# Row tiles of TensorE for the first filter and the constant rows, source indices turned on TensorE, and copies of the stream moved within a quad

## The chip, the cores and the metric

The kernel runs on one core of a Trainium2 chip. The time is the device time of one execution in microseconds. The engines of the core are TensorE (PE), VectorE (DVE), ScalarE (ACT), GpSimd (POOL) and SyncE (SP); PEld is TensorE's loading of weights.

## What is computed

A residual step of a graph network on 100000 atoms with 256 features and 25000 edges. With `h = relu(layernorm(x))` and `ssp(v) = softplus(v) - log 2`:

```python
def gnn(x, rbf, dist_cut, idx_i, idx_j, W_in2f, Wf1, bf1, Wf2, bf2, Wo1, bo1, Wo2, bo2):
    h = x @ W_in2f
    Wij = (ssp(rbf @ Wf1 + bf1) @ Wf2 + bf2) * dist_cut
    x_ij = h[idx_j] * Wij
    m = segment_sum(x_ij, idx_i, num_segments=n_atoms)
    m = ssp(m @ Wo1 + bo1) @ Wo2 + bo2
    return x + m

h = maximum(layernorm(x), 0)
return x + gnn(h, edge_attr_64, edge_weight1, src, dst, ...)
```

All is float32. `src` (the segment to add to) and `dst` (the row to gather) are random, sorted by `dst`; `edge_attr_64` has 64 features for each edge.

## The kernel before

The output of most atoms needs no edge: it is `x + h` plus one constant row (`lone_row`, the value of the output layers for a zero sum). So the kernel streams all of `x` through and adds, at its end, the difference for the atoms that have edges.

**Three stages.** The first counts the sources with one-hot matmuls and builds a table from atom to slot. The second is a loop over 49 quads: a quad `q` is 512 edges, in four tiles of 128, and two groups of 1024 stream rows. The third walks over the summed rows, 512 at a time, applies the output layers and adds the rows to the output.

**A quad in the loop.** The stream part is taken in four quarters, `b = 0..3`, of 512 rows each. ScalarE writes `relu` of the normed rows to `hs` (`norm_stream`). For quarters 0, 1 and 2 (`TENSOR_HALVES`) TensorE prepares `x + lone_row` in PSUM (`copy_x(q, b)`, lines 592 and 594): for each of two banks of `ps_u` a float32 matmul of 512 columns with the identity and a bf16 one with `lone_parts`, the constant row split into three bf16 parts in partitions 0, 1 and 2, the other rows being zero. VectorE then adds `ps_u` to `hs` (`combine`, line 892). All three copies use the same `ps_u`, so each waits for the add of the one ahead (`half_summed`). Quarter 3 is added on VectorE alone (lines 895 and 898).

The edge part runs a quad behind in its second half. In the order of one pass of TensorE's loop:

1. `ps_h` gets the projection of quad `q - 1` (line 605; waits for `h_t`, which ScalarE copies from the transposes at line 493);
2. copy 0 of quad `q`;
3. `ps_f` gets filter 2 of quad `q - 1` (lines 615 and 618; 615 adds a constant row from `filt_parts`, split in the same way);
4. `ps_a` gets filter 1 of quad `q` (line 626): two matmuls of 64 rows (the edge features) and 512 columns;
5. copy 1;
6. eight transposes of the normed gathered rows of quad `q` (line 635);
7. copy 2;
8. the merge of quad `q - 1` (lines 646 to 648): messages of one source within a pair of tiles are summed by a matmul with the 0/1 matrix `equal`.

ScalarE takes Exp of filter 1 (line 481), VectorE caps it (916), ScalarE takes Ln (486), norms the fourth quarter of the stream, and copies `h_t`; VectorE makes `soft` from `ps_a` and the logarithm (923). VectorE makes `equal` and `cover` (`find_equal`, line 859) by comparing a tile's sources, one in each partition (`src_f`), with the sources of the pair along the free axis. These come from `src_row`, which SyncE fills by loading one row of 512 indices into all 128 partitions (`load_row`, line 266). `message` (882) multiplies `ps_f` by the projected rows, `find_rows` picks the places to add to, and GpSimd adds the merged rows to `segment_sums` with accumulating DMAs, each pair of them waiting for the landing of the pair ahead.

**What sets the order.** Each engine has its own list, written out by hand, and semaphores join them. A wait at the head of an engine's list holds everything behind it. SyncE's list in a quad is: store of a group, load of a group, the edge features (after `filt1_done`), the row of sources (after `covered`, given by `find_equal`), store, load.

Of the kernel before, what the change touches and what calls it, by code (L numbers as in the profile page):

```python
# [6 lines left out]
P = 128  # L7
ATOMS, EDGES, F, R = 100000, 25000, 256, 64
KC = F // P
JT = 4  # L10
# [26 lines left out]
TENSOR_HALVES = (0, 1, 2)  # L37
assert GROUPS == 2 * QUADS and LOW * HIGH > ATOMS and SUM_ROWS == P * ZERO_STEPS * ZERO_A and HC <= P


def build(nc, x, src_cols, src_rows, dst_cols, attr_t, weight_cols, w_in, wf1, bf1, wf2, bf2, wo1, bo1, wo2, bo2, out):
# [3 lines left out]
    with ctx:  # L45
# [19 lines left out]
        attr = sb("attr", [R, 2, QE])  # L65
        src_row = sb("src_row", [P, 2, QE], i32)
# [15 lines left out]
        wf1_s = sb("wf1_s", [R, F])  # L82
# [18 lines left out]
        lone_sum = sb("lone_sum", [P, F])  # L101
        lone_parts = sb("lone_parts", [P, 2, F], bf16)
# [65 lines left out]
        row_loaded = sems("row_loaded", 2)  # L168
# [71 lines left out]

        def group_rows(dram, g):
            base = g * GR - OVERLAP if g else 0
            return dram[base:base + GR, :].rearrange("(p a) f -> p a f", a=GA)
# [11 lines left out]
        def _(sp):  # L255
# [6 lines left out]
            def load_attr(q):  # L262
                sp.dma_start(attr[:, q % 2], attr_t[:, q * QE:(q + 1) * QE]).then_inc(attr_loaded[q % 2], 16)

            def load_row(q):
                sp.dma_start(src_row[:, q % 2], src_rows[q:q + 1, :].partition_broadcast(P)
                             ).then_inc(row_loaded[q % 2], 16)
# [14 lines left out]
            load(3, wf1_s[:, :], wf1)  # L282
            for q in range(2):
                load_attr(q)
                load_row(q)
# [17 lines left out]
            for q in range(QUADS):  # L303
                for h in range(2):
# [7 lines left out]
                    if h == 0:  # L312
                        if q + 2 < QUADS:
                            sp.wait_ge(filt1_done, q + 1)
                            load_attr(q + 2)
                        if 0 < q < QUADS - 1:
                            sp.wait_ge(covered, q)
                            load_row(q + 1)
# [94 lines left out]
        def _(act):  # L413
# [54 lines left out]
            for q in range(QUADS):  # L468
# [11 lines left out]
                for k in range(KC):  # L480
                    ins = act.activation(soft[:, k], ps_a[:, k], ACT.Exp, bias=bf1_c[:, k:k + 1])  # L481
# [55 lines left out]
        def _(pe):  # L537
# [43 lines left out]
            for n in (3, 4, 6):  # L581
                pe.wait_ge(weights_in[n], 16)

            def copy_x(q, b):
# [12 lines left out]
            for q in range(QUADS + 1):  # L597
                s = q % 2
                back, front = q > 0, q < QUADS
                if back:  # L600
                    pe.wait_ge(h_t_ready, q)
                    rows = ps_h[:, :, :].rearrange("p k (a f) -> p (k a) f", f=F)
                    for j in range(JT):
                        for k in range(KC):
                            ins = pe.matmul(rows[:, j], h_t[:, k, bass.ts(j, P)], w_in_s[:, k],  # L605
                                            start=(k == 0), stop=(k == KC - 1))
                    ins.then_inc(proj_done, 1)
                if front:
                    copy_x(q, 0)
                if back:  # L610
                    pe.wait_ge(soft_ready, q)
                    if q > 1:
                        pe.wait_ge(rows_ready, 2 * q - 2)
                    for w in range(KC):
                        pe.matmul(ps_f[:, w], all_ones[:, :], flat(filt_parts[:, :, :]), start=True, stop=False)  # L615
                        for j in (2 * w, 2 * w + 1):
                            for k in range(KC):
                                ins = pe.matmul(ps_f[:, w, bass.ts(j % 2, F)], soft[:, k, bass.ts(j, P)], wf2_s[:, k],  # L618
                                                start=False, stop=(j % 2 == 1 and k == KC - 1))
                    ins.then_inc(filt2_done, 1)  # L620
                if front:
                    if q == 0:
                        pe.wait_ge(slots_made, 1)
                    pe.wait_ge(attr_loaded[s], 16 * (q // 2 + 1))
                    for c in range(KC):
                        ins = pe.matmul(ps_a[:, c], wf1_s[:, bass.ts(c, P)], attr[:, s], start=True, stop=True)  # L626
                    ins.then_inc(filt1_done, 1)
                    copy_x(q, 1)
                if back:
                    pe.wait_ge(proj_ready, q)  # L630
                if front:
                    pe.wait_ge(edges_normed, q + 1)
                    for k in range(KC):
                        for j in range(JT):
                            ins = pe.transpose(ps_h[:, k, bass.ts(j, P)], h_rows[:, j, bass.ts(k, P)], ident[:, :])
                    ins.then_inc(transposed, 1)
                if front:
                    copy_x(q, 2)
                if back:
                    pe.wait_ge(covered, q)  # L640
                    pe.wait_ge(msg_ready, q)
                    e = equal[:, (q - 1) % EN]
# [391 lines left out]
```

## Time and profile before

| | us |
|---|---|
| median of three runs | 1549.46 |
| lowest and highest | 1547.04, 1549.57 |
| the profiled execution, its own time | 1548.94 |
| its span in the profile | 1547.2 |
| busy in the span: TensorE / VectorE / ScalarE / GpSimd | 1438.7 / 1189.1 / 951.0 / 1063.0 |
| mean granted clock of TensorE | 0.979 |

The span is the time from the first to the last instruction; 1.7 us of the execution lie around it. Busy times overlap between engines. A float32 matmul stands in the trace as two passes, each with a weight load of its own, so a line's count there is twice the number in the code. The duration of a pass has a fixed tail that overlaps the next pass; what a pass costs in a stream is the distance from its start to the next start.

### The profile page before, as it was taken

The page shows a single profiled execution, that of the slowest core. Times are in us where ns is not written, and L with a number is a line of the kernel's source. Part 1 is how long each engine was busy: PE and PEld are TensorE (multiplying, and loading weights), DVE is VectorE, ACT ScalarE, POOL GpSimd, SP SyncE. Part 2 cuts the span into 40 slices and gives each one's busy share as a digit, 9 for nine tenths or more (in the row PEclk, how much of TensorE's full clock was granted, in tenths as well). Part 3 has the DMA queues.
Part 4 walks back from the last instruction along what each step waited for, and adds up shares of the span by engine and source line. Part 5 has one row for each costly group of instructions (what it writes and reads, how often), then busy time and mean ns, then how long its engine had stood idle before and what let it go on. Part 6 is the DMA issues. An engine that isn't in the chain of part 4 may idle for free.

```text
span 1547.2 us, 19405 instructions
## 1 busy us (share of the span) xinstructions
PE 1438.7 (93%) x5665; PEld 927.4 (60%) x5715; DVE 1189.1 (77%) x3280; ACT 951.0 (61%) x1865; POOL 1063.0 (69%) x804
## 2 busy tenths in 40 slices
PE   7688999999999999999999999999859999999994
PEld 2224666666666666666666666666536666666663
DVE  8998998999999999999999999999515554444442
ACT  0105778788777888778787777878524444444441
POOL 6001677777777777777777777676518878888886
PEclk9889999999999999999999999999979999999997
DMA  9994899999999999999999999998537887777775
GB/s 304 341 313 151 275 274 288 287 285 273 284 277 280 284 271 282 281 279 288 288 282 275 283 276 284 276 278 273 126 98 138 139 138 136 139 138 138 138 111 58
DMA packets 147625, 360.83 MB, mean 233 GB/s; under 512 B 21728, under 2 KB 100352, under 8 KB 122432
## 3 DMA queue, kind: packets, MB, share of 16 engines
q1 hardware_dynamic: 75392, 281.57, 53.6%
q0 software_dynamic: 72128, 78.02, 30.8%
q8 instruction: 46, 0.75, 0.2%
q14 instruction: 59, 0.48, 0.1%
HBM read 175.99 MB, written 183.53 MB: 232 GB/s over the span
## 4 chain that ended last, share of the span: by engine, by line
PE 60%; POOL 17%; DVE 11%; issue 9%; DMA 2%; ACT 1%; SPq 0%; DVEq 0%; POOLq 0%; ACTq 0%
PE ps_u L592 18%; POOL out_rows L407 17%; PE ps_h L605 11%; PE ps_f L618 11%; PE ps_a L626 6%; DVE hs L892 4%; PE ps_u L594 3%; PE ps_f L648 3%; PE ps_f L647 3%; PE ps_f L646 3%; DVE high_hot L773 3%; DVE low_hot L772 2%; PE ps_f L615 1%; DMA segment_sums<-row_now,add_idx 1%; PE ps_a L549 1%
## 5 line engine op out<-in xcount | busy, mean ns | idle before, releaser
L380 POOL DMA_INDIRECT segment_sums<-row_now,add_idx x196 | 319.9, 1632 | 169.1 <-DMA segment_sums<-row_now,add_idx 93.8
L444 ACT ACTIVATE hs<-xs,shift,rstd 128x256 f32<-128x256 f32 x784 | 404.5, 590 | 0.0
L407 POOL DMA_INDIRECT out_rows<-xg,out_idx x196 | 315.6, 1610 | 93.0 <-issue 64.5
L592 PE MATMUL ps_u<-xs,ident 128*128 128x512 f32 x588 | 309.0, 607 | 32.9 <-DVE hs L892 30.3
L370 POOL DMA_INDIRECT look_now<-slot_table,look_idx x196 | 222.8, 1136 | 153.2 <-DMA slot_table<-slots_i 93.8
L719 DVE BATCH_NORM_STATS2 stats<-xs 128x6 f32<-128x256 f32 x784 | 265.0, 411 | 0.0
L362 POOL DMA_INDIRECT xg<-in_x,dst_i x196 | 198.8, 1015 | 59.6 <-issue 54.4
L892 DVE TENSOR_TENSOR hs<-hs,ps_u 128x1024 f32<-128x1024 f32 x147 | 178.4, 1214 | 61.8 <-PE ps_u L594 58.7
L618 PE MATMUL ps_f<-wf_s,soft 128*128 128x256 f32 x784 | 185.2, 379 | 0.1
L592 PEld LDWEIGHTS ps_u<-xs,ident 128*128 128x128 f32 x588 | 103.6, 189 | 132.8 <-issue 126.5
L962 DVE TENSOR_SCALAR xs<-xs 128x1024 f32<-128x1024 f32 x49 | 36.3, 740 | 189.5 <-ACT xs L515 189.5
L677 PE MATMUL ps_u<-wo_s,xs 128*128 128x256 f32 x784 | 179.1, 382 | 2.4 <-DVE xg L979 2.4
L605 PE MATMUL ps_h<-w_in_s,h_t 128*128 128x256 f32 x784 | 179.0, 382 | 2.3 <-ACT h_t L493 2.3
L618 PEld LDWEIGHTS ps_f<-wf_s,soft 128*128 128x128 f32 x784 | 149.0, 190 | 29.3
L605 PEld LDWEIGHTS ps_h<-w_in_s,h_t 128*128 128x128 f32 x784 | 149.8, 191 | 24.0 <-ACT h_t L493 3.2
L677 PEld LDWEIGHTS ps_u<-wo_s,xs 128*128 128x128 f32 x784 | 146.3, 192 | 21.5 <-issue 3.2
L433 ACT ACTIVATE h_rows<-xg,shift,rstd 128x256 f32<-128x256 f32 x196 | 101.7, 589 | 66.3 <-DVE shift L766 66.3
L481 ACT ACTIVATE soft<-ps_a,bf_c 128x512 f32<-128x512 f32 x98 | 62.1, 684 | 94.9 <-PE ps_a L626 94.9
L515 ACT ACTIVATE xs<-ps_a,bo_c 128x512 f32<-128x512 f32 x50 | 31.7, 684 | 115.4 <-PE ps_a L666 115.4
L549 PE MATMUL ps_a<-high_hot,low_hot 128*128 128x392 f16 x392 | 85.8, 347 | 14.8 <-DVE high_hot L773 14.8
L626 PE MATMUL ps_a<-attr,wf_s 64*128 64x512 f32 x196 | 97.1, 615 | 0.0
L515 ACT ACTIVATE xs<-ps_h,bo_c 128x512 f32<-128x512 f32 x48 | 30.4, 684 | 107.7 <-PE ps_h L666 107.7
(128 smaller groups left out, 2201.9 us busy)
## 6 DMA issues: line engine op xcount, KB each, us to landing
xs<-in_x SPq DMA_DIRECT2D x98, 1024.0 KB, 7.9
out_rows<-hs SPq DMA_DIRECT2D x98, 1024.0 KB, 5.0
segment_sums<-zeros SPq DMA_DIRECT2D x5, 5280.0 KB, 38.4
row_now<-segment_sums SPq DMA_DIRECT2D x49, 528.0 KB, 3.9
src_row<-in_src_rows SPq DMA_DIRECT2D x49, 256.0 KB, 8.7
attr<-in_attr_t SPq DMA_DIRECT2D x49, 128.0 KB, 8.3
xg<-in_x,dst_i POOLq DMA_INDIRECT x196, 3.0
look_now<-slot_table,look_idx POOLq DMA_INDIRECT x196, 5.2
```

The lines of the kernel that those rows point to most:

```text
L362: pool.indirect_dma_start(xg[:, q % XG, j], None, x[:, :], at(dst_i[:, c:c + 1])).then_inc(gathered[q % XG], 16)
L370: pool.indirect_dma_start(look_now[:, q % 4, j:j + 1], None, table[:, :], at(look_idx[:, c:c + 1])).then_inc(looked[q % 4], 16)
L380: pool.indirect_dma_start(sums[:, :], at(add_idx[:, q % RN, j:j + 1]), row_now[:, q % RN, j], None, compute_op=ALU.add).then_inc(added, 16)
L407: pool.indirect_dma_start(out[:, :], at(out_idx[:, q % 4, j:j + 1]), f_out_rows[:, q % 4, j], None, compute_op=ALU.add).then_inc(out_added ...
L444: ins = act.activation(hs[:, g % HS, a], xs[:, g % XS, a], ACT.Relu, bias=shift[:, q % 2, c:c + 1], scale=rstd[:, q % 2, c:c + 1])
L592: pe.matmul(ps_u[:, k], ident[:, :], xs[:, g % XS, a0 + 2 * k:a0 + 2 * k + 2] .rearrange("p a f -> p (a f)"), start=True, stop=False)
L605: ins = pe.matmul(rows[:, j], h_t[:, k, bass.ts(j, P)], w_in_s[:, k], start=(k == 0), stop=(k == KC - 1))
L618: ins = pe.matmul(ps_f[:, w, bass.ts(j % 2, F)], soft[:, k, bass.ts(j, P)], wf2_s[:, k], start=False, stop=(j % 2 == 1 and k == KC - 1))
L626: ins = pe.matmul(ps_a[:, c], wf1_s[:, bass.ts(c, P)], attr[:, s], start=True, stop=True)
L677: ins = pe.matmul(rows[:, j], f_soft_rows[:, q % 2, k, bass.ts(j, P)], wo2_s[:, k], start=(k == 0), stop=(k == KC - 1))
L719: ins = dve.bn_stats(stats[:, q % 2, h * GA + a], xs[:, g % XS, a])
L892: dve.tensor_tensor(flat(out_rows), flat(out_rows), flat(ps_u[:, :, :]), ALU.add).then_inc(half_summed, 1)
```

## The change

There are three parts.

**Row tiles.** A matmul whose operands lie in 32 or 64 partitions uses a tile of so many rows of TensorE's array. The two bf16 matmuls with `all_ones` in a copy, and the two in filter 2, now take 32 partitions each, the one of bank 0 partitions 0 to 31 and the one of bank 1 partitions 32 to 63, and stand next to each other. For that the three bf16 parts of each constant row are laid into partitions 0 to 2 and 32 to 34 (`picks`). In filter 1 the edge features of the first 256 edges of a quad lie in partitions 0 to 63 and those of the second 256 in partitions 64 to 127, with `wf1` loaded into both halves; its two matmuls of 512 columns become four of 256 columns, two in each half, and `ps_a` holds the half of the edges in its bank index.

**Turned indices.** `load_row`, its DMA and the tensor `src_row` are gone. TensorE turns four columns of `src_f`, each read as 128 equal columns, with transposes into bank 0 of `ps_a` (`turn_row`), after `soft_ready` of the same quad. `find_equal` reads that bank, and filter 1 of the next quad waits for `covered`.

**Order.** Copy 2 moves behind the merge. On VectorE, `find_equal` moves from ahead of the quad's first statistics to behind the add of copy 0, and the statistics of the gathered rows move ahead of the message.

```diff
-                    ins = pe.matmul(ps_u[:, k], all_ones[:, :], flat(lone_parts[:, :, :]), start=False, stop=True)
+                for k in range(2):
+                    ins = pe.matmul(ps_u[:, k], all_ones[bass.ts(k, BAND), :], flat(lone_parts[bass.ts(k, BAND), :, :]),
+                                    start=False, stop=True)
...
+            def turn_row(q):
+                pe.wait_ge(soft_ready, q + 1)
+                for j in range(JT):
+                    c = q * JT + j
+                    ins = pe.transpose(ps_a[:, 0, bass.ts(j, P)], src_f[:, c:c + 1].broadcast_to([P, P]), ident[:, :])
+                ins.then_inc(row_turned, 1)
+
+            def filter_2(q):
+                if q:
+                    pe.wait_ge(rows_ready, 2 * q)
+                for w in range(KC):
+                    pe.matmul(ps_f[:, w], all_ones[bass.ts(w, BAND), :], flat(filt_parts[bass.ts(w, BAND), :, :]),
+                              start=True, stop=False)
...
+            def filter_1(q):
+                if q == 0:
+                    pe.wait_ge(slots_made, 1)
+                else:
+                    pe.wait_ge(covered, q)
+                pe.wait_ge(attr_loaded[q % 2], 16 * (q // 2 + 1))
+                for c in range(KC):
+                    for h in range(2):
+                        ins = pe.matmul(ps_a[:, h, bass.ts(c, QE // 2)], wf1_s[h * R:(h + 1) * R, bass.ts(c, P)],
+                                        attr[h * R:(h + 1) * R, q % 2], start=True, stop=True)
+                ins.then_inc(filt1_done, 1)
...
+            for q in range(QUADS):
+                if q:
+                    project(q - 1)
+                copy_x(q, 0)
+                if q:
+                    turn_row(q - 1)
+                    filter_2(q - 1)
+                filter_1(q)
+                copy_x(q, 1)
+                turn_edges(q)
+                if q:
+                    merge(q - 1)
+                copy_x(q, 2)
...
+            dve.tensor_tensor(picks[:, :], ident[:, 0:3], ident[:, BAND:BAND + 3], ALU.add).then_inc(setup_done, 1)
...
-                if q:
-                    find_equal(q - 1)
                 if more:
                     stream_stats(q + 1, 0)
                 combine(q, 0)
                 if q:
+                    find_equal(q - 1)
+                if more:
+                    edge_stats(q + 1)
+                if q:
                     message(q - 1)
                     find_rows(q - 1)
-                if more:
-                    edge_stats(q + 1)
                 combine(q, 1)
```

How this stands in the engines' lists, at three places. The first is TensorE from the end of copy 0 over both filters to copy 1; `xs,ident` and `lone_parts` are a copy, `filt_parts` and `wf_s,soft` filter 2, `attr,wf_s` filter 1. Before:

```order
L592 MATMUL ps_u<-xs,ident 128x512
L594 MATMUL ps_u<-lone_parts,all_ones 128x512
L615 MATMUL ps_f<-filt_parts,all_ones 128x512
L618 MATMUL ps_f<-wf_s,soft 128x256 x4
L615 MATMUL ps_f<-filt_parts,all_ones 128x512
L618 MATMUL ps_f<-wf_s,soft 128x256 x4
L626 MATMUL ps_a<-attr,wf_s 128x512 x2
L592 MATMUL ps_u<-xs,ident 128x512
L594 MATMUL ps_u<-lone_parts,all_ones 128x512
```

and with the change:

```order
L590 MATMUL ps_u<-xs,ident 128x512 x2
L593 MATMUL ps_u<-lone_parts,all_ones 128x512 x2
L610 MATMUL ps_a<-ident,src_f 128x128 x4
L617 MATMUL ps_f<-filt_parts,all_ones 128x512 x2
L622 MATMUL ps_f<-wf_s,soft 128x256 x8
L634 MATMUL ps_a<-attr,wf_s 128x256 x4
L590 MATMUL ps_u<-xs,ident 128x512 x2
L593 MATMUL ps_u<-lone_parts,all_ones 128x512 x2
L644 MATMUL ps_h<-ident,h_rows 128x128 x8
```

The four turns of `src_f` have come in ahead of filter 2, the constant rows stand in pairs, and filter 1 is four matmuls of 256 columns.

The second is TensorE from the transposes of the gathered rows (`ident,h_rows`) over the merge (`msg,equal`) to the next projection (`w_in_s,h_t`). Before:

```order
L635 MATMUL ps_h<-ident,h_rows 128x128 x8
L592 MATMUL ps_u<-xs,ident 128x512
L594 MATMUL ps_u<-lone_parts,all_ones 128x512
L592 MATMUL ps_u<-xs,ident 128x512
L594 MATMUL ps_u<-lone_parts,all_ones 128x512
L646 MATMUL ps_f<-msg,equal 128x256
L647 MATMUL ps_f<-msg,equal 128x256
L648 MATMUL ps_f<-msg,equal 128x256
L646 MATMUL ps_f<-msg,equal 128x256
L647 MATMUL ps_f<-msg,equal 128x256
L648 MATMUL ps_f<-msg,equal 128x256
L605 MATMUL ps_h<-w_in_s,h_t 128x256 x8
```

and with the change:

```order
L644 MATMUL ps_h<-ident,h_rows 128x128 x8
L654 MATMUL ps_f<-msg,equal 128x256
L655 MATMUL ps_f<-msg,equal 128x256
L656 MATMUL ps_f<-msg,equal 128x256
L654 MATMUL ps_f<-msg,equal 128x256
L655 MATMUL ps_f<-msg,equal 128x256
L656 MATMUL ps_f<-msg,equal 128x256
L590 MATMUL ps_u<-xs,ident 128x512 x2
L593 MATMUL ps_u<-lone_parts,all_ones 128x512 x2
L602 MATMUL ps_h<-w_in_s,h_t 128x256 x8
```

Copy 2 has moved from between the transposes and the merge to between the merge and the projection.

The third is VectorE from the last add of a quad's quarter 3 (`hs,lone_row`) on; `hs,ps_u` is the add of a copy, `stats<-xs` and `stats<-xg` are statistics of stream and gathered rows. Before:

```order
L898 TENSOR_TENSOR hs<-hs,lone_row 128x1024
L859 SCALAR_TENSOR_TENSOR equal,cover<-src_row,src_f,mask 128x128
L859 SCALAR_TENSOR_TENSOR equal,cover<-src_row,src_f,mask 128x256
L859 SCALAR_TENSOR_TENSOR equal,cover<-src_row,src_f,mask 128x128
L859 SCALAR_TENSOR_TENSOR equal,cover<-src_row,src_f,mask 128x256
L719 BN_STATS stats<-xs 128x6 x8
L892 TENSOR_TENSOR hs<-hs,ps_u 128x1024
L882 TENSOR_TENSOR msg<-ps_f,proj 128x1024
L869 COPY row_now<-src_f 128x4
L871 SCALAR_TENSOR_TENSOR spare<-cover,sum_trash 128x4
L875 TENSOR_TENSOR add_idx<-look_now,spare 128x4
L726 BN_STATS stats<-xg 128x6 x4
```

and with the change:

```order
L926 TENSOR_TENSOR hs<-hs,lone_row 128x1024
L745 BN_STATS stats<-xs 128x6 x8
L920 TENSOR_TENSOR hs<-hs,ps_u 128x1024
L887 SCALAR_TENSOR_TENSOR equal,cover<-ps_a,src_f,mask 128x128
L887 SCALAR_TENSOR_TENSOR equal,cover<-ps_a,src_f,mask 128x256
L887 SCALAR_TENSOR_TENSOR equal,cover<-ps_a,src_f,mask 128x128
L887 SCALAR_TENSOR_TENSOR equal,cover<-ps_a,src_f,mask 128x256
L752 BN_STATS stats<-xg 128x6 x4
L910 TENSOR_TENSOR msg<-ps_f,proj 128x1024
L897 COPY row_now<-src_f 128x4
L899 SCALAR_TENSOR_TENSOR spare<-cover,sum_trash 128x4
L903 TENSOR_TENSOR add_idx<-look_now,spare 128x4
```

The four comparisons have moved behind the statistics and the add of copy 0 and read `ps_a`, and the message stands behind the statistics of the gathered rows.

## Rows read from the trace of the kernel before

**Rows 1.** Busy us (instructions) of each engine in the loop, clock, DMA.

```profile
130.00:1100.00 970.00, 936.23 (x3587) 615.43 (x3634) 874.06 (x2339) 773.99 (x1582) 701.21 (x557) 1.00 0.91 276
```

**Rows 2.** The chain of waits in order of time: start, us, what.

```profile
175.81 3.45 PE ps_h L605 x16
...
1084.66 3.45 PE ps_h L605 x16
```

**Rows 3.** Timeline of TensorE in one quad: start, us, instructions, idle before.

```profile
502.23 2.10 PE L592 MATMUL ps_u<-xs,ident 128*128 128x512 f32 x4
...
504.38 0.38 PE L615 MATMUL ps_f<-filt_parts,all_ones 128*128 128x512 bf16 x1
...
504.59 1.89 PE L618 MATMUL ps_f<-wf_s,soft 128*128 128x256 f32 x8
...
506.54 1.89 PE L618 MATMUL ps_f<-wf_s,soft 128*128 128x256 f32 x8
...
512.52 1.04 PE L635 MATMUL ps_h<-ident,h_rows 128*128 128x128 f32 x8
...
514.16 1.10 PE L592 MATMUL ps_u<-xs,ident 128*128 128x512 f32 x2 [0.60 <-DVE hs L892]
...
516.38 0.59 PE L646 MATMUL ps_f<-msg,equal 128*128 128x256 f32 x2
```

**Rows 4.** Groups by line: busy us, mean ns of one, idle before.

```profile
L859 DVE SCALAR_TENSOR_TENSOR equal<-src_row,src_f,mask 128x128 f32<-128x128 int32 x196 | 70.1, 414 | 0.0
...
L895 DVE TENSOR_TENSOR hs<-hs,xs 128x1024 f32<-128x1024 f32 x49 | 59.7, 1218 | 0.0
...
L635 PE MATMUL ps_h<-ident,h_rows 128*128 128x128 f32 x392 | 50.8, 273 | 0.0
```

**Rows 5.** Timeline of VectorE over one quad.

```profile
498.89 1.21 DVE L892 TENSOR_TENSOR hs<-hs,ps_u 128x1024 f32<-128x1024 f32 x1
...
502.93 0.34 DVE L859 SCALAR_TENSOR_TENSOR equal<-src_row,src_f,mask 128x128 f32<-128x128 int32 x1
...
504.29 2.71 DVE L719 BATCH_NORM_STATS2 stats<-xs 128x6 f32<-128x256 f32 x8
...
506.92 1.20 DVE L892 TENSOR_TENSOR hs<-hs,ps_u 128x1024 f32<-128x1024 f32 x1
...
512.79 1.22 DVE L892 TENSOR_TENSOR hs<-hs,ps_u 128x1024 f32<-128x1024 f32 x1 [1.38 <-PE ps_u L594]
...
519.10 1.22 DVE L892 TENSOR_TENSOR hs<-hs,ps_u 128x1024 f32<-128x1024 f32 x1
```

**Rows 6.** Timeline of ScalarE and TensorE from the logarithm to the projection.

```profile
514.68 1.06 ACT L486 ACTIVATE soft<-soft 128x1024 f32<-128x1024 f32 x1 [1.08 <-DVE soft L916]
...
517.61 1.05 ACT L493 ACTIVATE h_t<-ps_h 128x512 f32<-128x512 f32 x2
...
518.97 1.24 PE L605 MATMUL ps_h<-w_in_s,h_t 128*128 128x256 f32 x5
```

**Rows 7.** Timelines in narrow stretches around filter 1, TensorE and its weight loads.

```profile
508.36 0.69 PE L626 MATMUL ps_a<-attr,wf_s 64*128 64x512 f32 x1
...
508.89 1.45 PE L626 MATMUL ps_a<-attr,wf_s 64*128 64x512 f32 x3
...
510.27 0.70 PE L592 MATMUL ps_u<-xs,ident 128*128 128x512 f32 x1
...
511.23 0.38 PE L594 MATMUL ps_u<-lone_parts,all_ones 128*128 128x512 bf16 x1
...
508.35 0.29 PEld L626 LDWEIGHTS ps_a<-attr,wf_s 64*128 64x128 f32 x2 [0.33 <-issue]
```

**Rows 8.** Timeline of TensorE in the first stage, 98-row matmuls between 128-row ones.

```profile
118.17 0.83 PE L577 MATMUL ps_h<-before,totals 98*128 98x392 f16 x4
...
118.84 0.33 PE L573 MATMUL ps_h<-taken,below 128*128 128x392 f16 x1
```

**Rows 9.** Timeline of GpSimd, first accumulating DMA of a quad.

```profile
869.64 1.64 POOL L380 DMA_INDIRECT segment_sums<-row_now,add_idx  x1 [2.24 <-DMA segment_sums<-row_now,add_idx]
```

More of the change, by code:

```diff
@@ L281, in _ @@
             load(8, bf1_c[:, :], bf1)
[L282 removed]
+            for i in range(2):
+                load(3, wf1_s[i * R:(i + 1) * R, :], wf1)
             for q in range(2):
                 load_attr(q)
[L285 removed]
             load(2, weight[:, :], weight_cols)
@@ L593, in copy_x @@
                               .rearrange("p a f -> p (a f)"), start=True, stop=False)
-                    ins = pe.matmul(ps_u[:, k], all_ones[:, :], flat(lone_parts[:, :, :]), start=False, stop=True)
+                for k in range(2):
+                    ins = pe.matmul(ps_u[:, k], all_ones[bass.ts(k, BAND), :], flat(lone_parts[bass.ts(k, BAND), :, :]),
+                                    start=False, stop=True)
                 ins.then_inc(x_copied, 1)
[L597 to L602, printed above, removed]
-                    for j in range(JT):
[L604 to L642, printed above, removed]
-                    rows = ps_f[:, :, :].rearrange("p k (a f) -> p (k a) f", f=F)
-                    for w in range(2):
-                        o, j = w * PAIR_W, 2 * w
-                        pe.matmul(rows[:, j], e[:, o:o + P], msg[:, (q - 1) % 2, j], start=True, stop=False)
-                        pe.matmul(rows[:, j], e[:, o + P:o + 2 * P], msg[:, (q - 1) % 2, j + 1], start=False, stop=True)
-                        pe.matmul(rows[:, j + 1], e[:, o + 2 * P:o + 3 * P], msg[:, (q - 1) % 2, j + 1], start=True, stop=True
-                                  ).then_inc(merged, 1)
@@ new lines, in project @@
+            def project(q):
+                pe.wait_ge(h_t_ready, q + 1)
+                rows = ps_h[:, :, :].rearrange("p k (a f) -> p (k a) f", f=F)
+                for j in range(JT):
+                    for k in range(KC):
+                        ins = pe.matmul(rows[:, j], h_t[:, k, bass.ts(j, P)], w_in_s[:, k],
+                                        start=(k == 0), stop=(k == KC - 1))
+                ins.then_inc(proj_done, 1)
+            def turn_row(q):
+                pe.wait_ge(soft_ready, q + 1)
+                for j in range(JT):
+                    c = q * JT + j
+                    ins = pe.transpose(ps_a[:, 0, bass.ts(j, P)], src_f[:, c:c + 1].broadcast_to([P, P]), ident[:, :])
+                ins.then_inc(row_turned, 1)
@@ new lines, in filter_2 @@
+            def filter_2(q):
[4 more added lines that the diff above has]
+                              start=True, stop=False)
+                for w in range(KC):
+                    for j in (2 * w, 2 * w + 1):
+                        for k in range(KC):
+                            ins = pe.matmul(ps_f[:, w, bass.ts(j % 2, F)], soft[:, k, bass.ts(j, P)], wf2_s[:, k],
+                                            start=False, stop=(j % 2 == 1 and k == KC - 1))
+                ins.then_inc(filt2_done, 1)
@@ new lines, in turn_edges, with merge @@
+            def turn_edges(q):
+                pe.wait_ge(edges_normed, q + 1)
+                if q:
+                    pe.wait_ge(proj_ready, q)
+                for k in range(KC):
+                    for j in range(JT):
+                        ins = pe.transpose(ps_h[:, k, bass.ts(j, P)], h_rows[:, j, bass.ts(k, P)], ident[:, :])
+                ins.then_inc(transposed, 1)
+            def merge(q):
+                pe.wait_ge(covered, q + 1)
+                pe.wait_ge(msg_ready, q + 1)
+                e, m = equal[:, q % EN], msg[:, q % 2]
+                rows = ps_f[:, :, :].rearrange("p k (a f) -> p (k a) f", f=F)
+                for w in range(2):
+                    o, j = w * PAIR_W, 2 * w
+                    pe.matmul(rows[:, j], e[:, o:o + P], m[:, j], start=True, stop=False)
+                    pe.matmul(rows[:, j], e[:, o + P:o + 2 * P], m[:, j + 1], start=False, stop=True)
+                    pe.matmul(rows[:, j + 1], e[:, o + 2 * P:o + 3 * P], m[:, j + 1], start=True, stop=True
+                              ).then_inc(merged, 1)
```

51 lines of the change are left out of this document (28 added, 23 removed).

## The prediction

> **What bounds the kernel now.** I read the table by stretches first, for the stages [rows 1]. The stretch from 130 to 1100 us is the loop over the 49 quads; after it comes the last stage, which the change does not touch. In the loop TensorE's matmuls are busy 936 of 970 us at the full clock and VectorE 874: two engines are close to full, so the question is which ring of waits between them closes last. The chain of waits gives the period: the projection of a quad starts at 175.81 and, 45 quads on, at 1084.66 [rows 2], so one quad takes 20.20 us, and the loop repeats to a hundredth. An edit is worth its microseconds per quad times 48.
>
> Next, TensorE's timeline in one quad [rows 3]. A start-to-start distance is the cost. One copy (four 512-column f32 passes, two bf16 ones) is 504.38 - 502.23 = 2.15; a bf16 pass is 504.59 - 504.38 = 0.216, so a f32 512-column pass is (2.15 - 0.43)/4 = 0.43. Filter 2 runs from 504.38 to 508.27 (eight passes of 0.216 after 506.54): 3.89. Eight transposes take 1.04 with the last one's 0.27 of its own [rows 4], so (1.04 - 0.27)/7 = 0.11 each. Six merges of two passes are 2.59, projection's sixteen passes 3.45. The row at 514.16 says that TensorE had stood idle 0.60 us for VectorE's `hs` of line 892: copy 2 had to wait until the sum of copy 1 had read `ps_u`. With that the period is full: 3.45 + 3 x 2.15 + 3.89 + filter 1 2.10 + eight transposes 0.87 + 2.59 + the wait 0.77 (513.39 to 514.16) = 20.12, of 20.20.
>
> **A second ring lies just behind.** Copy 1 ends, VectorE adds it (512.79), caps `soft`, ScalarE takes Ln (514.68), norms a quarter of the stream, and copies `h_t` (517.61 + 1.05 = 518.66) [rows 5, 6]: 5.87 us in which nothing waits for the wait at 514.16. Then projection can start: VectorE's end at 514.01 to TensorE's start at 514.16, and 0.08 more for a first weight load (that pair takes 1.10 us), is 0.23. From projection (518.97) to the next add of copy 1 (512.79 + 20.20 = 532.99) is 14.02. The ring is 5.87 + 0.23 + 14.02 = 20.12: only 0.08 under the period. The later copy 2 hides the 0.77 us wait, but the gain stops at 0.08 us a quad, unless the path from projection to copy 1 gets shorter. That path decides.
>
> **What a change of tile shape costs.** Filter 1 is the one 64-row matmul in the loop, and the trace shows what it costs to enter and to leave [rows 7]. Filter 2's stream ends at 508.27, the 64-row matmul starts at 508.36 with its weight load at 508.35, and its second is not at +0.43 but at 508.89, +0.53: 0.09 of draining and 0.10 of exposed weight load. On leaving the same again: due at 510.18, it starts at 510.27, and the bf16 one two passes on is at 511.23, 0.96 instead of 0.86 later. In and out: 0.38 us. It is not the number of rows: 98-row matmuls between 128-row ones at 118.17 follow in 0.67 for four, 0.167 each, with no gap [rows 8].
>
> **Part by part, on the path from projection to copy 1.** The 32-row tiles are bf16, so their first load may be cheaper than the f32 0.10; the nearest row is that of the 64-row tile, and I take 0.17 in and 0.19 out, 0.36 in all (bounds 0.34 and 0.39).
> - A pair of constant-row matmuls in two row tiles: nothing in the trace runs two tiles at once. Bounds: one pass, 0.22, and two, 0.43. I take 0.27: one pass and half a weight load for the second tile.
> - Copy 0: 1.72 + 0.36 + 0.27 = 2.35, +0.20.
> - Turning the row of indices: four transposes of 0.11, +0.44. It is in line behind `soft_ready`, which VectorE gives before 519.10, while this turn is not due until 5.8 us after projection's start: no wait.
> - Filter 2: 0.36 + 0.27 + 3.46 = 4.09, +0.20.
> - Filter 1: before 2.10. Now eight 256-column passes in the order low, low, high, high; if the halves overlap, five steps of 0.216 are 1.08, eight serial ones 1.72. Eight weight loads at the transposes' pace of 0.11 need 0.88. I take 1.15 + 0.38 = 1.53, -0.57.
> - Copy 1 up to its last pass: 1.72 + 0.17 + 0.27 = 2.16, +0.01.
>
> Sum: +0.28. The ring becomes 20.40, 0.20 over the period. TensorE's own sum becomes 3.45 + 3 x 2.35 + 0.44 + 4.09 + 1.53 + 0.87 + 2.59 = 20.02, so the `h_t` ring closes last and projection shows a wait of about 0.4 for ScalarE. 48 x 0.20 = 9.6 us.
>
> A sentence on the skill apart: the Trainium skill's page "TensorE: Matmul & The Clock Gate", section "Part 3: Packing small matmuls", puts a second tile's start some 4 ns after the first; no row here shows it, and by it each of three pairs would be 0.05 shorter, the period 20.25, the time 1552. The same section says that a weight load overlaps matmuls in flight only in other row groups; the trace disagrees, since the second load of filter 1 ends 0.29 us after 508.35, inside the first matmul, which has the same rows [rows 7]. By that rule four loads of 0.10 would show in filter 1, and the time would be 1578.
>
> **What lies beside the path.** VectorE: its four comparisons keep their sizes (414 ns on average [rows 4]) but read `ps_a` in PSUM, where a 128x1024 add costs the same (1.20 at 506.92 [rows 5]) as one from SBUF alone (1.22, line 895 [rows 4]), so nothing. They move behind copy 0's add, and filter 1 now waits for them. In phase from projection's start: VectorE adds copy 0 at about 6.8, compares from 8.0 to 9.3; filter 1 is due at 10.3. About 1 us of cover. Queued behind that wait on TensorE are filter 1, copy 1, transposes, merges. Ring by ring: VectorE from copy 1's add to the next comparisons' end is (519.10 - 512.79) + (502.93 - 498.89) + (506.92 - 504.29) + 1.20 + (504.29 - 502.93) = 15.54 [rows 5]; with 0.12 to resume, filter 1 1.53, copy 1 2.16 and 0.28 to start VectorE it is 19.6: under 20.40, but a floor for any gain. The message waits no more, since filter 2 ends before VectorE gets there; copy 1's add waits 2 us. Copy 2's sum is ready when merges end. SyncE loses the row's load and its wait for `covered`, one of 128 x 2 KB a quad; GpSimd, whose accumulating DMAs already wait up to 2.2 us for landings [rows 9], gets a little room and nothing to do with the ring. Setup gains one small VectorE operation and one split weight DMA, together some 0.3 us. The end of the loop adds a row turn, 0.4 us, partly behind landings. Total about +10 on the profiled execution's 1548.94; the median is 0.5 above that: **1559**.
>
> **Rivals.**
> - *Tiles do not overlap* (they take turns on TensorE): +0.38, +0.44, +0.38, 0.00, +0.19 = +1.39, period 21.5, +63 us: 1612. For it: f32 matmuls of two passes each, ordered so that equal tiles adjoin. Against: the two halves write different banks and read different partitions.
> - *Entering and leaving 32-row tiles costs nothing*: copy 0 -0.16, turn +0.44, filter 2 -0.16, filter 1 -0.57, copy 1 -0.16 = -0.61, ring 19.51; VectorE's ring of 19.4 to 19.6 is then level with it. 0.69 x 48 = 33: 1516; with half the cost, 1538. For it: only a f32, 64-row switch is measured. Against: both of its parts (drain, exposed load) would be there for any shape. The Trainium skill's "TensorEngine Tiling (Array Packing)", section "Key Properties", has every change of tiling mode drain the engine; the one switch in the trace agrees.
> - *The comparisons become the bound*: if the four from PSUM took over 2.3 us instead of 1.36, filter 1 would wait for `covered` by all that is over. At 3 us it is 0.7 x 48 on top: 1593.
> - *Overlap at its best*: 0.34, 0.22 and 1.08 everywhere: the path is unchanged (+0.00), the period 20.12, 1546. This is the forecast's own lower end. Its upper end, 0.39, 0.32 and 1.5, gives +0.88, period 21.0: 1588.
>
> **How the numbers follow.** Forecast with its ends 0.63 (0.06 of it below 1546, 0.13 within 0.2%), no overlap 0.12, free or half free switches 0.22, comparisons 0.03. A measurement tells 0.2%, 3.1 us. Faster 0.28, same 0.13, slower 0.59. The range goes from the free switches to the forecast's upper end and a little over: 1516 to 1590, leaving out the case without overlap and the tails.
>
> **What would show it.** Right: starts of projection 20.4 apart; gaps of 0.1 and late second matmuls around each `lone_parts` and `filt_parts` pair; the two of a pair under 0.1 apart; no wait of copy 2 for `hs`; TensorE waiting for `h_t`; copy 1's add waiting about 2 us. Wrong: pairs 0.2 apart (no overlap), no gap at the pairs (free switches), filter 1 waiting for the comparisons, or a period under 20.1.

## The result: 1524.7 us, and the profile after

| | before | changed |
|---|---|---|
| median, us | 1548.90 | 1524.67 |
| lowest and highest | 1547.04, 1549.57 | 1523.66, 1525.60 |
| the profiled execution, span | 1548.94, 1547.2 | 1523.66, 1521.9 |

The ratio is 0.9845, with an interval of 0.9828 to 0.9862. The change makes the kernel 24 us faster, where 10 us slower was forecast. That is 0.50 us less in each of 48 quads. In the experiments below three executions far above the others of their kernels (1565.1, 1603.2 and 5328.5 us) are left out.

In the table by stretches, the one that answers to [rows 1]: the stretch taken for the loop now ends at 1080 us. The granted clock is full as before (1.00), and TensorE is 98% busy.

```profile
130.00:1080.00 950.00, 928.26 (x4040) 607.87 (x4039) 875.39 (x2340) 777.55 (x1589) 695.05 (x560) 1.00 0.89 269
```

The chain of waits, against [rows 2]: projection starts.

```profile
173.27 3.72 PE ps_h L602 x16
192.89 3.72 PE ps_h L602 x16
...
1058.95 3.72 PE ps_h L602 x16
```

Most quads take 19.62 us (192.89 - 173.27), and 45 of them take 885.68, 19.68 each, since some are longer. Before it was 20.20.

TensorE's timeline of one quad, against [rows 3] (start, us, instructions, idle before). L590 and L593 are a copy, L610 the turn of indices, L617 and L622 filter 2, L634 filter 1.

```profile
507.70 3.72 PE L602 MATMUL ps_h<-w_in_s,h_t 128*128 128x256 f32 x16 [0.35 <-ACT h_t L490]
511.26 1.88 PE L590 MATMUL ps_u<-xs,ident 128*128 128x512 f32 x4
513.08 0.39 PE L593 MATMUL ps_u<-lone_parts,all_ones 32*128 32x512 bf16 x2
513.39 0.65 PE L610 MATMUL ps_a<-ident,src_f 128*128 128x128 f32 x4
513.98 0.39 PE L617 MATMUL ps_f<-filt_parts,all_ones 32*128 32x512 bf16 x2
514.29 3.72 PE L622 MATMUL ps_f<-wf_s,soft 128*128 128x256 f32 x16
517.95 1.14 PE L634 MATMUL ps_a<-attr,wf_s 64*128 64x256 f32 x8
519.01 1.98 PE L590 MATMUL ps_u<-xs,ident 128*128 128x512 f32 x4
520.93 0.39 PE L593 MATMUL ps_u<-lone_parts,all_ones 32*128 32x512 bf16 x2
...
524.76 1.88 PE L590 MATMUL ps_u<-xs,ident 128*128 128x512 f32 x4
...
527.32 3.72 PE L602 MATMUL ps_h<-w_in_s,h_t 128*128 128x256 f32 x16 [0.36 <-ACT h_t L490]
```

The wait for VectorE's `hs` at copy 2 [rows 3] is gone, and projection waits for ScalarE's `h_t`. The second ring does bound, as the prediction had it. Two of its other members, against [rows 5, 6], in the timelines of VectorE and ScalarE:

```profile
521.43 1.22 DVE L920 TENSOR_TENSOR hs<-hs,ps_u 128x1024 f32<-128x1024 f32 x1 [0.83 <-PE ps_u L593]
...
526.22 1.05 ACT L490 ACTIVATE h_t<-ps_h 128x512 f32<-128x512 f32 x2
```

From projection to copy 1's add it is 521.43 - 507.70 = 13.73, where 14.02 stood before and 14.30 was forecast; from that add back to projection 527.32 - 521.43 = 5.89, where 6.10 was forecast. The sum is 19.62, the period.

Narrow stretches of TensorE and its weight loads show how tiles run, against [rows 7]:

```profile
517.95 0.49 PE L634 MATMUL ps_a<-attr,wf_s 64*128 64x256 f32 x2
...
518.26 0.38 PE L634 MATMUL ps_a<-attr,wf_s 64*128 64x256 f32 x2
...
518.48 0.38 PE L634 MATMUL ps_a<-attr,wf_s 64*128 64x256 f32 x2
...
518.70 0.38 PE L634 MATMUL ps_a<-attr,wf_s 64*128 64x256 f32 x2
...
513.07 0.09 PEld L593 LDWEIGHTS ps_u<-lone_parts,all_ones 32*128 32x128 bf16 x2 [0.76 <-issue]
```

The eight passes of filter 1 run as four pairs, 0.31, 0.22 and 0.22 apart. The two of each pair overlap wholly: two of 0.38 cover 0.38. The rows do not say which half a pass belongs to; I take it that each pair has one of each half. For a constant pair both weight loads together take 0.09, and both matmuls fit into 0.39, where one alone takes 0.38.

### The profile page after: what moved, and what is told of

It reads as the page before. It is cut to its first block, busy times and chain, and to the rows that moved or that the text cites. A ratio compares the mean times of both kernels' runs of the same rounds, so it can differ in the third digit from the quotient of the medians.

```text
span 1521.9 us, 20192 instructions
## 1 busy us (share of the span) xinstructions
PE 1423.4 (94%) x6107; PEld 914.1 (60%) x6107; DVE 1188.3 (78%) x3281; ACT 950.3 (62%) x1865; POOL 1050.9 (69%) x804
## 4 chain that ended last, share of the span: by engine, by line
PE 41%; POOL 18%; DVE 15%; issue 11%; ACT 9%; DMA 5%; SPq 0%; DVEq 0%; POOLq 0%; ACTq 0%
POOL out_rows L404 17%; PE ps_u L590 11%; PE ps_h L602 11%; PE ps_f L622 10%; ACT hs L441 6%; DVE hs L920 4%; DMA xs<-in_x 4%; PE ps_a L634 3%; DVE high_hot L799 3%; ACT h_t L490 3%; DVE low_hot L798 2%; PE ps_u L593 2%; DVE soft L944 2%; PE ps_a L610 2%; DVE stats L745 1%
## 5 line engine op out<-in xcount | busy, mean ns | idle before, releaser
L367 POOL DMA_INDIRECT look_now<-slot_table,look_idx x196 | 216.1, 1102 | 155.4 <-DMA slot_table<-slots_i 96.0
L590 PE MATMUL ps_u<-xs,ident 128*128 128x512 f32 x588 | 281.5, 601 | 2.2 <-DVE hs L920 2.2
L359 POOL DMA_INDIRECT xg<-in_x,dst_i x196 | 194.6, 993 | 59.6 <-issue 56.2
L602 PE MATMUL ps_h<-w_in_s,h_t 128*128 128x256 f32 x784 | 183.9, 388 | 19.9 <-ACT h_t L490 19.9
L622 PE MATMUL ps_f<-wf_s,soft 128*128 128x256 f32 x784 | 182.3, 386 | 0.0
L602 PEld LDWEIGHTS ps_h<-w_in_s,h_t 128*128 128x128 f32 x784 | 146.1, 191 | 52.6 <-ACT h_t L490 34.4
L590 PEld LDWEIGHTS ps_u<-xs,ident 128*128 128x128 f32 x588 | 107.6, 190 | 94.1 <-issue 89.0
L622 PEld LDWEIGHTS ps_f<-wf_s,soft 128*128 128x128 f32 x784 | 145.0, 190 | 28.8 <-issue 11.1
L692 PE MATMUL ps_a<-hs,wo_s 128*128 128x512 f32 x200 | 91.9, 603 | 1.2 <-ACT hs L504 1.2
```

Of the source, the lines that this page charges most:

```text
L359: pool.indirect_dma_start(xg[:, q % XG, j], None, x[:, :], at(dst_i[:, c:c + 1])).then_inc(gathered[q % XG], 16)
L367: pool.indirect_dma_start(look_now[:, q % 4, j:j + 1], None, table[:, :], at(look_idx[:, c:c + 1])).then_inc(looked[q % 4], 16)
```

## The experiments

Each is timed beside the kernel before, 1548.1 to 1549.9 in its sets; the ratio is to it. To compare with the changed kernel I take 1524.7.

### Undoing one part at a time

**Constant rows on 128 rows again.**

```diff
-                    ins = pe.matmul(ps_u[:, k], all_ones[bass.ts(k, BAND), :], flat(lone_parts[bass.ts(k, BAND), :, :]),
+                    ins = pe.matmul(ps_u[:, k], all_ones[:, :], flat(lone_parts[:, :, :]),
...
-                    pe.matmul(ps_f[:, w], all_ones[bass.ts(w, BAND), :], flat(filt_parts[bass.ts(w, BAND), :, :]),
+                    pe.matmul(ps_f[:, w], all_ones[:, :], flat(filt_parts[:, :, :]),
```

> The changed kernel with the eight constant-row matmuls of a quad back on 128 rows (no pairs); the filter-1 tiles, the turned indices and the order stay. Theory A (a pair in two 32-row tiles costs one pass of 0.216, but entering and leaving its shape costs about 0.25: 0.10 before the pair, 0.095 behind it, 0.05 or more of exposed load): on the path from projection to copy 1 the four changes are -0.04, -0.08, +0.12 and nothing, so the period stays at 19.62 within 0.1 and the time at 1524 within 4 us: the pairs bring nothing. Rival B (the pairs are the source of the gain, 0.216 saved each, switches nearly free): +0.2 x 3 on the path, period 20.2, about 1555 us.

Measured: 1526.9 us, ratio 0.9863 (0.9844 to 0.9883). Theory A holds: the interval overlaps that of the changed kernel. The timeline of TensorE shows where the saved pass goes:

```profile
513.84 1.02 PE L590 MATMUL ps_u<-xs,ident 128*128 128x512 f32 x2
...
515.99 0.60 PE L608 MATMUL ps_a<-ident,src_f 128*128 128x128 f32 x4
516.43 0.38 PE L615 MATMUL ps_f<-filt_parts,all_ones 128*128 128x512 bf16 x1
...
520.40 1.13 PE L630 MATMUL ps_a<-attr,wf_s 64*128 64x256 f32 x8
```

Copy 0 takes 515.99 - 513.84 = 2.15 with two passes on 128 rows and took 2.13 with the pair. The turn behind it takes 0.44 without and 0.59 with changes of shape around it. Filter 2 takes 3.97 both ways. Only in copy 1 something is saved: its last pass starts 2.03 us after its first without the pair (521.47 to 523.50) and 1.92 with it (519.01 to 520.93), since the way out of the tile comes after VectorE can start. In all, the path gains nothing.

**Filter 1 undivided.**

```diff
-                    for h in range(2):
-                        ins = pe.matmul(ps_a[:, h, bass.ts(c, QE // 2)], wf1_s[h * R:(h + 1) * R, bass.ts(c, P)],
-                                        attr[h * R:(h + 1) * R, q % 2], start=True, stop=True)
+                    ins = pe.matmul(ps_a[:, c], wf1_s[0:R, bass.ts(c, P)], attr[:, q % 2], start=True, stop=True)
```

> The changed kernel with filter 1 as before: two matmuls of 64 rows and 512 columns, features in 64 partitions. All else stays. Theory A (filter 1's four passes of 0.43 became four steps of 0.216, so it lost 0.85 us of the ring that bounds): the period goes from 19.62 to 20.45, the time to about 1564 us, with TensorE still waiting for h_t. Rival B (filter 1 was hidden behind other work and the order made the gain): within 5 us of 1524.7.

Measured: 1566.6 us, ratio 1.0117 (1.0100 to 1.0134), slower than before the change. Theory A holds, within 3 us. The chain of waits gives 525.33 - 504.84 = 20.49 for a quad:

```profile
504.84 3.72 PE ps_h L602 x16
...
525.33 3.72 PE ps_h L602 x16
```

So without filter 1's tiles the other parts together cost 18 us, and the tiles are worth 42.

**Copy 2 ahead of the merge.**

```diff
                 turn_edges(q)
+                copy_x(q, 2)
                 if q:
                     merge(q - 1)
-                copy_x(q, 2)
```

> The changed kernel with copy 2 back between the transposes and the merge. Theory A: copy 2 has to wait for the add of copy 1 again, about 0.65 us (the transposes end 0.93 after copy 1, the add 1.9 after it), TensorE's own sum of about 19.2 becomes 19.9, and the h_t ring of 19.62 is under it: period 19.9, about 1538 us. Rival B (the order made the whole gain): about 1549 us, as before the change. Rival C (it is hidden): 1524.7.

Measured: 1532.8 us, ratio 0.9897 (0.9881 to 0.9914), 8 us over the changed kernel, not 13. Theory A's period of 19.9 is there (512.03 to 531.91 in the chain of waits), but the expectation set it against 19.62 and not against the 19.68 that the changed kernel takes on average, some 10 us. The list of waits from 200 to 1050 us has the wait back:

```profile
PE ps_u L590 <- DVE hs L920: 19.6, 43, 0.5
```

**Indices loaded by DMA.**

```diff
+                        if 0 < q < QUADS - 1:
+                            sp.wait_ge(covered, q)
+                            load_row(q + 1)
...
-                    turn_row(q - 1)
...
-                    row = ps_a[:, 0, 2 * w * P:(2 * w + 2) * P]
+                    row = src_row[:, q % 2, 2 * w * P:(2 * w + 2) * P]
```

> The changed kernel with the row of source indices loaded into all partitions by DMA again and no turn of it on TensorE; filter 1 no longer waits for the comparisons. Theory A (the turn costs TensorE 0.59 us on the path, and the comparisons' ring goes): the h_t ring becomes 19.05, about 1498 us. Rival B (the loads of x, which VectorE already waits for in some quads, bind once the period shrinks, and the extra 256 KB a quad make them later): period 19.6 or more, 1520 us or more. The truth between them tells how much of the room the DMA engines leave.

Measured: 1502.7 us, ratio 0.9708 (0.9692 to 0.9724): 22 us faster than the changed kernel. The turn of the indices is a loss, together with the wait of filter 1 for the comparisons that came with it; this run does not separate the two. Both theories have a share: quiet quads take 498.24 - 479.28 = 18.96, but across more of them (768.13 to 921.77, eight quads) it is 19.21.

```profile
479.28 3.72 PE ps_h L611 x16
498.24 3.72 PE ps_h L611 x16
...
768.13 3.72 PE ps_h L611 x16
921.77 3.72 PE ps_h L611 x16
```

In the list of waits VectorE waits for look-ups that land late, and for loads of `x`:

```profile
DVE add_idx L902 <- DMA look_now<-slot_table,look_idx: 13.1, 18, 1.5
...
DVE stats L744 <- DMA xs<-in_x: 9.8, 12, 1.6
```

### One part alone, and the price of overlap

**Filter 1's tiles in the kernel before.** The same edit as undone above, put into the kernel before, with its data layout and nothing else.

> The kernel before with one part of the change alone: filter 1 in two row tiles of 64, the features in both halves of the partitions. Theory A (this part is the whole gain and more: 2.10 us become 1.25 on both rings): period 20.20 - 0.85 = 19.35, about 1508 us, with copy 2 still waiting 0.6 us for the add of copy 1. Rival B (it needs the new order or the turned indices with it): 1525 us or more.

Measured: 1525.7 us, ratio 0.9858 (0.9837 to 0.9879). This hits rival B's number. The chain and the waits show the reason:

```profile
332.20 3.45 PE ps_h L610 x16
351.55 3.45 PE ps_h L610 x16
390.98 3.45 PE ps_h L610 x16
```

```profile
DVE add_idx L882 <- DMA look_now<-slot_table,look_idx: 26.3, 17, 2.5
```

The first quad takes theory A's 19.35 to the hundredth, the next two 39.43, 0.73 more: about every second or third quad a table look-up of GpSimd lands after VectorE wants it, and everything behind `add_idx` in VectorE's list, the add of copy 1 first, is late. So the tiles need neither the new order nor the turned indices to give 19.35, but they need look-ups in time. The changed kernel has no such wait in its list; the section on the look-ups below tests both.

**No pairs, indices loaded.** The edits of the first and the fourth experiment together.

> The changed kernel with the row of indices loaded by DMA and with the constant rows on 128 rows: filter-1 tiles and the new order remain. Theory A (pairs bring nothing, since what the second pass saves the change of shape takes): as with the pairs, 1503 within 4 us. Rival B (now that the pairs of copy 0 and of filter 2 stand next to each other and share one entry and one exit, they save 0.4 a quad): about 1520 us.

Measured: 1507.0 us, ratio 0.9731 (0.9714 to 0.9747). Theory A's number is met at its edge, and rival B's 1520 is out, but B has a part of the truth. A quiet quad takes 424.17 - 405.01 = 19.16 here, in the chain of waits, and 18.96 with the pairs:

```profile
405.01 3.72 PE ps_h L609 x16
424.17 3.72 PE ps_h L609 x16
```

Two things make the 0.2. In the kernel with pairs (the fourth experiment) copy 0's pair and filter 2's adjoin, and no change of shape lies between them; they start 0.23 apart:

```profile
484.65 0.39 PE L602 MATMUL ps_u<-lone_parts,all_ones 32*128 32x512 bf16 x2
484.88 0.38 PE L620 MATMUL ps_f<-filt_parts,all_ones 32*128 32x512 bf16 x2
```

Copy 0 and filter 2 together take 5.99 us there (482.84 to 488.83) and 6.12 here (408.57 to 414.69), so sharing one entry and one exit saves 0.13. The other 0.1 is copy 1's, as in the first experiment. In the medians 4 us remain, and the intervals overlap, so the times by themselves do not show that pairs pay.

**Both of a pair in one row tile.**

```diff
-                    ins = pe.matmul(ps_u[:, k], all_ones[bass.ts(k, BAND), :], flat(lone_parts[bass.ts(k, BAND), :, :]),
+                    ins = pe.matmul(ps_u[:, k], all_ones[0:BAND, :], flat(lone_parts[0:BAND, :, :]),
```

> The changed kernel with both matmuls of each constant pair in partitions 0 to 31, one row tile, so that they cannot overlap; the shape, the entries and exits and the results are the same. Theory A (two row tiles run a pair in the time of one pass): each pair takes 0.216 longer, three lie on the path: period 19.62 + 0.65 = 20.27, about 1556 us. Rival B (the pair's low cost comes from the small tile, not from overlap): 1525 within 5 us.

Measured: 1556.5 us, ratio 1.0052 (1.0035 to 1.0069). Theory A to half a microsecond: overlap is real and worth 0.22 a pair. The timeline has a pair in 0.60 instead of 0.39:

```profile
527.12 0.60 PE L593 MATMUL ps_u<-lone_parts,all_ones 32*128 32x512 bf16 x2
527.65 0.65 PE L610 MATMUL ps_a<-ident,src_f 128*128 128x128 f32 x4
```

From pair to turn it is 0.53 here and 0.31 in the changed kernel.

### The look-ups, and a faster kernel

```diff
             look(1)
+            look(2)
...
-                if q + 2 < QUADS:
-                    look(q + 2)
+                if q + 3 < QUADS:
+                    look(q + 3)
```

This edit of GpSimd's list went into four kernels. The first has loaded indices and no pairs.

> The kernel with loaded rows and no pairs, and GpSimd looks up the slots three quads ahead, not two. With loaded rows most quads took 18.95 us but some waited for a look-up's landing (13 us in all) and the ring through it. Theory A (the lateness of the look-up is the whole rest): 18.95 in every quad, about 1489 us. Rival B (the transfers are late because the DMA engines are full): 1500 us or more.

Measured: 1501.3 us, ratio 0.9696 (0.9680 to 0.9713). Theory A is wrong by 12 us, and rival B's number is met, though not its reason (full DMA engines), which nothing here tests. VectorE's wait for look-ups is gone from the list, which is worth 6 us, but this kernel's quiet quads take 19.16 (499.71 - 480.55 in the chain of waits), not the 18.95 of the kernel with pairs that I had set in, and 11 waits for loads of `x` (6.6 us) are left.

**The tiles alone, with early look-ups.**

> The kernel before with filter 1 in row tiles alone, plus look-ups three quads ahead. With the tiles alone undisturbed quads took 19.35 us, as expected, but VectorE waited 26 us for late look-ups, and the time was 1525.7, not 1508. Theory A (the late look-ups took the rest of the gain): 19.35 in every quad, 1508 us. Rival B (the accumulating DMAs or the loads hold it): 1520 us or more.

Measured: 1507.3 us, ratio 0.9731 (0.9717 to 0.9744). Theory A holds: 35 quads in 985.81 - 308.56 = 677.25, 19.35 each.

```profile
308.56 3.45 PE ps_h L611 x16
...
985.81 3.45 PE ps_h L611 x16
```

**The kernel before with early look-ups**, the control for it.

> The kernel before with look-ups three quads ahead, nothing else: a control for the last kernel with row tiles. Theory A (at 20.20 us a quad the late look-ups are hidden, VectorE waits 7.6 us for them in all and TensorE's start of projection never moves): 1549 within 2 us. Rival B (look-ups held the kernel before as well, and the earlier look-up explains part of the 1507): 1540 us or less.

Measured: 1548.9 us in each of two executions, beside 1549.9 for the kernel before; no interval can be given from two. Theory A holds: at 20.20 us a quad late look-ups cost nothing.

**The changed kernel with early look-ups.**

> The changed kernel with look-ups three quads ahead, nothing else. Theory A (at its period of 19.62 the look-ups are in time, since the place of add_idx comes later in VectorE's list, and the last 0.07 a quad over 19.62 are waits for loads of x): 1524 us within 3. Rival B (look-ups already held it): 1520 us or less.

Measured: 1524.8 us, ratio 0.9841 (0.9827 to 0.9854). No change, as theory A has it: with `find_rows` behind the gathered statistics the look-ups were in time already.

**`h_t` earlier.** The kernel of loaded indices, no pairs and early look-ups, and on ScalarE:

```diff
-                norm_stream(q, 3)
-
                 act.wait_ge(transposed, q + 1)
...
                 ins.then_inc(h_t_ready, 1)
+                norm_stream(q, 3)
```

> The last kernel (loaded rows, no pairs, filter-1 tiles, copy 2 behind the merge, look-ups three quads ahead), and ScalarE copies h_t ahead of the stream's fourth quarter, not behind it. In that kernel a quad takes 19.17 us and TensorE still waits 0.4 for h_t. Theory A (the ring through h_t bounds there): it gets 2 us shorter and goes slack; next are TensorE's own sum, 3.45 + 3 x 2.15 + 3.89 + 1.25 + 0.87 + 2.59 = 18.50, and VectorE's 18.49: period 18.6 to 18.8, about 1475 to 1485 us. Rival B (the loads of x and the look-ups hold the period): 1495 us or more.

Measured: 1491.2 us, ratio 0.9619 (0.9606 to 0.9632), the fastest of all and 10 us under the kernel without this edit. TensorE's matmuls no longer wait for `h_t`, which shows that this ring bounded that kernel. Theory A's period of 18.6 to 18.8 is there in the quiet quads: 187.23 - 168.50 = 18.73. About half of the 48 steps from projection to projection are like this one; 13 take some 18.94, and 12 take from 19.2 to 20.1, such as the one with a late load of `x`, 739.86 - 720.09 = 19.77. With these the time lies between the two theories. (The profiled execution, 1495.9 us, was the longest of five.)

```profile
168.50 3.62 PE L610 MATMUL ps_h<-w_in_s,h_t 128*128 128x256 f32 x16
187.23 3.62 PE L610 MATMUL ps_h<-w_in_s,h_t 128*128 128x256 f32 x16
...
720.09 3.62 PE L610 MATMUL ps_h<-w_in_s,h_t 128*128 128x256 f32 x16
739.86 3.62 PE L610 MATMUL ps_h<-w_in_s,h_t 128*128 128x256 f32 x16
```

```profile
DVE hs L916 <- ACT hs L451: 12.1, 30, 3.0
DVE stats L741 <- DMA xs<-in_x: 12.0, 14, 1.5
PE ps_f L652 <- DVE msg L906: 8.1, 23, 0.5
```

TensorE now waits for VectorE's message in some quads, and VectorE for loads and for ScalarE's norms. That the loads are late because the DMA engines are nearly full was not tried.

## Why the prediction was wrong

**Right: which ring bounds.** The wait at copy 2 went, the ring through `h_t` took over, and TensorE's wait for it is 0.35 (0.4 was forecast). The third experiment prices the move of copy 2, and the last shows that the ring bounds in a kernel with loaded indices; in the changed kernel the sum of 19.62 below, equal to the period, says so.

**Wrong: the size of the path.** From the rows above, in microseconds:

| step | forecast | measured |
|---|---|---|
| projection | 3.45 | 511.26 - 507.70 = 3.56 |
| copy 0 | 2.35 | 513.39 - 511.26 = 2.13 |
| turn of the indices | 0.44 | 513.98 - 513.39 = 0.59 |
| filter 2 | 4.09 | 517.95 - 513.98 = 3.97 |
| filter 1 | 1.53 | 519.01 - 517.95 = 1.06 |
| copy 1, to VectorE's add | 2.44 | 521.43 - 519.01 = 2.42 |
| from that add to projection | 6.10 | 5.89 |
| sum | 20.40 | 19.62 |

The rows of this table cut a change of shape wherever the next line starts. Filter 1's own change, forecast at 0.38, is there in full, but spread: 0.10 in filter 2's 3.97 (517.86 to 517.95), 0.10 in filter 1's first step of 0.31, 0.09 before 519.01 and 0.10 in copy 1's first load. Put together by the prediction's own terms, the errors are:

| term | forecast | measured |
|---|---|---|
| three constant pairs with their changes of shape | 0.63 + 0.63 + 0.44 = 1.70 | 0.41 + 0.15 + 0.41 + 0.32 = 1.29 |
| filter 1 with its change of shape | 1.53 | 1.06 + 0.20 = 1.26 |
| projection and the way to its start | 3.45 + 6.10 = 9.55 | 3.56 + 5.89 = 9.45 |

(The four numbers of the pairs are what copy 0, the turn, filter 2 and copy 1 took beyond their f32 passes of 1.72, 0.44, 3.46 and 1.72; filter 2 and copy 1 also without filter 1's 0.10, and copy 1 without the 0.28 to start VectorE.)

The step that failed is the pricing of this path; its mechanism, overlap and a change of shape around it, was right, and two of its terms were too large. The larger error is the constant pairs, 0.41: I gave the entry 0.17 and the second tile 0.05, and the second tile starts with the first, with 0.10 of draining and no load to be seen. The other is filter 1's stream, 0.27: I took 1.15, with 1.08 as the best, from an order of passes in which two passes of the same half follow each other, and the stream is four steps, 0.86. That best case was not a bound: it rested on an order that no row showed. The last 0.10 is TensorE's start after a wait: I took 0.15 from its wait for VectorE, and after ScalarE's `h_t` (526.22 + 1.05 = 527.27) it starts 0.05 later. The 0.08 for a first weight load, which I had set there, stands inside projection's 3.56. With filter 1 alone put right the ring would be 20.13, hardly under the 20.20 of before; it takes the pairs too.

With these terms the sum turns from +0.20 to -0.58 a quad. The "best overlap" case gave 0.00 on the path and was to be the forecast's lower end. Measured path and restart lie 0.50 below that. That 1524.7 still lies in the stated range of 1516 to 1590 is luck: the range reached below 1546 only for the sake of free switches, which did not happen.

Off the path, copy 1's add waits 0.83 us and not about 2, and filter 1 has about 0.1 us of cover behind the comparisons (their last row ends at 517.75, filter 1 is due at 517.86) and not 1: both shrank with the period.

**The rivals.** *No overlap* is refuted for the constant pairs by the seventh experiment, which takes it away and is 32 us slower, and for filter 1 by its four steps. (Its price has a slip: it charges the pairs' changes of shape 0.38 where the forecast has 0.36; with 0.36 it is +1.33 and 1609 us.) *Free switches* came out with a time near the measured one (1516) but is not what happened: 0.10 of draining stands before each tile, and the first experiment shows that the pairs gain nothing, where free switches would have made them worth 0.22 each. *The comparisons as bound* did not come at its price, since they take 1.36 us from PSUM as well (516.31 to 517.66), and filter 1's matmuls waited for them in four quads only:

```profile
PE ps_a L634 <- DVE equal L887: 1.6, 4, 0.7
```

With the cover nearly gone comes most of the last 0.06 a quad (2.3 us of some 3 in 45 quads): six times in the loop the chain runs from a late load of `x` over the statistics and the comparisons to filter 1, as here.

```profile
424.47 9.63 DMA xs<-in_x
434.79 1.47 DVE stats L745 x5
436.83 1.12 DVE hs L920
438.14 1.18 DVE equal L887 x7
439.36 1.13 PE ps_a L634 x8
```

**Turned indices.** +0.44 on the path was forecast, 0.59 is there (0.15 of it changes of shape, counted with the pairs above), and taking it out gives 22 us. The change's net of -24 is made of parts: filter 1's tiles -42, the later copy 2 -8, the pairs -2 at most by their medians, the turned indices +22. They do not add up exactly, since each is priced with the others in place. What the new order of VectorE's list is worth by itself was not tried: no run undoes it alone.

**Two tiles at once.** The Trainium skill's "TensorE: Matmul & The Clock Gate", section "Part 3: Packing small matmuls", has tiles of different rows start about 4 ns apart. The trace agrees as far as its hundredths of a microsecond tell, for bf16 (two in 0.39, one in 0.38) and for f32 passes too. The same section of the Trainium skill lets a weight load overlap matmuls in flight only in other row groups. The trace disagrees here as it did before the change: only the first loads of filter 1 show, as 0.31 in place of 0.22, and those at 518.27 and 518.48 run beside passes that use both halves of the rows.

## What to carry to other kernels

A matmul with half the rows, split along its columns over two row tiles, takes half the time even in f32 (0.86 us for 1.72, besides 0.38 for the change of shape that was there before). Where it lies on the ring that bounds, all of it comes back, once nothing else is late. A short bf16 pass does not pay for a change of shape on both sides: 0.22 saved against 0.10 in, 0.10 out and an exposed load. Two such pairs that shared one change saved 0.13 us a quad in the timeline, too little to be clear in the time. Price a change that has several parts part by part: here one part that cost 22 us was carried by one that brought 42. And ask for each helper transfer how late it may be at the new period; a look-up that cost nothing at 20.2 us a quad cost 18 us at 19.35.

## What was unexpected of the hardware

- In f32 too, passes in two row tiles pair up: filter 1's four matmuls of two passes each run in four steps, 0.31, 0.22 and 0.22 us apart, not in five or eight.
- Entering a 32-row tile with bf16 weights costs 0.10 us of draining (copy 0's four f32 passes end at 512.98, the pair starts at 513.08) and next to nothing for the loads: two loads together take 0.09, and in the fourth experiment the next pair starts 0.23 after the first, where a pass alone is 0.216.
- A weight load of one column read 128 times over (the turned indices) runs at the pace of ordinary transposes: four in 0.44 us in the first experiment.
